# Four bodies per turn in the edge loops of a graph network, with sum banks rotating over body borders

### Which function is being tuned?

```python
# first block, for each of 4 layers, 4 relations (6250 nodes, 100000 edges, 256 columns)
h = jnp.einsum('ni,rio->rno', X, W)
msg = h[etype, src] * inv_deg[:, None]
agg = jax.ops.segment_sum(msg, dst, num_segments=X.shape[0])
out = agg + X @ root + bias
...
out = jax.nn.elu(out)
return out + X
```

### What was edited?

The loops over bodies of TensorE, ScalarE, GpSimd and VectorE go through a new helper that puts four bodies into one turn; bodies that are over (48 mod 4, 49 mod 4 or 47 mod 4) are written out ahead of the loop. SyncE's loops stay. The bank of a sum is no longer read from a fixed table of 17 entries but is the running number of the slot modulo 4, so that each sum waits for the add four slots earlier, also over the border of a body.

```diff
-SUM_BANKS = (4, 5, 6, 7, 4, 5, 6, 7, 4, 5, 6, 4, 5, 6, 4, 5, 6)
+SUM_SLOTS = 4
+AT_ONCE = 4
...
-    def sums(self, s):
-        return self.c.bank[SUM_BANKS[s]][:, 0:D]
+    def sums(self, s, phase):
+        return self.c.bank[4 + (s + phase * SLOTS) % SUM_SLOTS][:, 0:D]
...
-            before = max(k for k in range(s - SLOTS, s) if SUM_BANKS[k] == SUM_BANKS[s])
-            pe.wait_ge(self.added, n * SLOTS + (SLOTS + before + 1))
-            self.nc.tensor.matmul(self.sums(s), self.hot[:, s, :], self.msg[:, s, :], start=True, stop=True).then_inc(self.summed, 1)
+            pe.wait_ge(self.added, n * SLOTS + (SLOTS + s - SUM_SLOTS + 1))
+            self.nc.tensor.matmul(self.sums(s, phase), self.hot[:, s, :], self.msg[:, s, :], start=True, stop=True).then_inc(self.summed, 1)
             after(s)
+
+
+def each_body(eng, first, last, body):
+
+    n = (last - first) // AT_ONCE
+    for i in range(first, last - n * AT_ONCE):
+        body(i, i)
+    first = last - n * AT_ONCE
+    with eng.Fori(0, n) as g:
+        for j in range(AT_ONCE):
+            body(g * AT_ONCE + (first + j), first + j)
...
-                    with pe.Fori(1, NT) as i:
-                        edges.tensor(pe, i + l * NT, both(post.tensor(pe, i + l * NT), work.tensor(pe, i, True, True)))
+
+                    def body(i, phase):
+                        edges.tensor(pe, i + l * NT, phase + l * NT,
+                                     both(post.tensor(pe, i + l * NT), work.tensor(pe, i, True, True)))
+
+                    each_body(pe, 1, NT, body)
...
-                    with pool.Fori(0, NT) as i:
-                        edges.gpsimd(pool, i + l * NT, c.tabs[l % 2])
+                    each_body(pool, 0, NT, lambda i, phase: edges.gpsimd(pool, i + l * NT, c.tabs[l % 2]))
...
-                    with dve.Fori(1, NT) as i:
+
+                    def body(i, phase):
                         n = i + l * NT
                         tiles = body_tiles(dve, c, i)
-                        edges.vector(dve, tiles, n, both(post.vector(dve, n, tiles[SLOTS], work.cols),
-                                                         work.vector(dve, i, True, True)))
+                        edges.vector(dve, tiles, n, phase + l * NT,
+                                     both(post.vector(dve, n, tiles[SLOTS], work.cols), work.vector(dve, i, True, True)))
+
+                    each_body(dve, 1, NT, body)
```

More of the change, by code:

```diff
@@ L552, in begin_vector, with vector @@
             self.one_hot(0, u)
-    def vector(self, dve, tiles, n, after, last=False):
+    def vector(self, dve, tiles, n, phase, after, last=False):
         for h, (s0, w) in enumerate(HALVES):
@@ L562, in vector @@
                 at = self.c.agg[:, ds(t * D, D)]
-                self.nc.vector.tensor_tensor(at, at, self.sums(s), ALU.add).then_inc(self.added, 1)
+                self.nc.vector.tensor_tensor(at, at, self.sums(s, phase), ALU.add).then_inc(self.added, 1)
                 if not (last and h == 1):
@@ L570, in vector, with tensor @@
                 after(s)
-    def tensor(self, pe, n, after):
+    def tensor(self, pe, n, phase, after):
         for s in range(SLOTS):
@@ L1257, in _ @@
                     work.begin_tensor(pe)
-                    edges.tensor(pe, l * NT, work.tensor(pe, 0, True, False))
+                    edges.tensor(pe, l * NT, l * NT, work.tensor(pe, 0, True, False))
                     pe.wait_ge(s_w, (l + 2) * 64)
-                    with pe.Fori(1, NT) as i:
-                        edges.tensor(pe, i + l * NT, both(post.tensor(pe, i + l * NT), work.tensor(pe, i, True, True)))
+                    def body(i, phase):
+                        edges.tensor(pe, i + l * NT, phase + l * NT,
+                                     both(post.tensor(pe, i + l * NT), work.tensor(pe, i, True, True)))
+                    each_body(pe, 1, NT, body)
                     drain(both(post.tensor(pe, (l + 1) * NT), work.tensor(pe, NT, False, True)))
@@ L1265, in _, with last_body @@
                     pe.sem_inc(s_tabs, 1)
-                with pe.Fori(0, NT) as i:
-                    edges.tensor(pe, i + LASTL * NT, nothing)
+                def last_body(i, phase):
+                    edges.tensor(pe, i + LASTL * NT, phase + LASTL * NT, nothing)
+                each_body(pe, 0, NT, last_body)
             @block.scalar
@@ L1325, in _ @@
                         edges.scalar_hots(act, l * NT + 1, h)
-                    with act.Fori(1, NT) as i:
+                    def body(i, phase):
                         n = i + l * NT
@@ L1337, in _ @@
                         edges.scalar_hots(act, n + 1, 1)
+                    each_body(act, 1, NT, body)
                     t = ranked_tile(act, c, NT - 1)
@@ L1346, in _, with last_body @@
                     edges.scalar_hots(act, LASTL * NT + 1, h)
-                with act.Fori(1, NT - 1) as i:
+                def last_body(i, phase):
                     post.exponential(act, i + LASTL * NT)
@@ L1351, in _ @@
                         edges.scalar_hots(act, i + (LASTL * NT + 1), h)
+                each_body(act, 1, NT - 1, last_body)
                 for n in range(DEPTH * NT - 1, DEPTH * NT + 1):
@@ L1387, in _, with body @@
                     gate(dve, c)
-                    edges.vector(dve, body_tiles(dve, c, 0), l * NT, work.vector(dve, 0, True, False))
+                    edges.vector(dve, body_tiles(dve, c, 0), l * NT, l * NT, work.vector(dve, 0, True, False))
                     dve.wait_ge(s_vec, l * 48 + 96)
-                    with dve.Fori(1, NT) as i:
+                    def body(i, phase):
                         n = i + l * NT
                         tiles = body_tiles(dve, c, i)
-                        edges.vector(dve, tiles, n, both(post.vector(dve, n, tiles[SLOTS], work.cols),
-                                                         work.vector(dve, i, True, True)))
+                        edges.vector(dve, tiles, n, phase + l * NT,
+                                     both(post.vector(dve, n, tiles[SLOTS], work.cols), work.vector(dve, i, True, True)))
+                    each_body(dve, 1, NT, body)
                     t = ranked_tile(dve, c, NT - 1)
@@ L1399, in _, with last_body @@
                 gate(dve, c)
-                edges.vector(dve, body_tiles(dve, c, 0), LASTL * NT, nothing)
+                edges.vector(dve, body_tiles(dve, c, 0), LASTL * NT, LASTL * NT, nothing)
                 dve.wait_ge(s_vec, LASTL * 48 + 96)
-                with dve.Fori(1, NT - 1) as i:
+                def last_body(i, phase):
                     n = i + LASTL * NT
                     tiles = body_tiles(dve, c, i)
-                    edges.vector(dve, tiles, n, post.vector(dve, n, tiles[SLOTS], 1, last=True))
+                    edges.vector(dve, tiles, n, phase + LASTL * NT, post.vector(dve, n, tiles[SLOTS], 1, last=True))
+                each_body(dve, 1, NT - 1, last_body)
                 tiles = body_tiles(dve, c, NT - 1)
-                edges.vector(dve, tiles, DEPTH * NT - 1, post.vector(dve, DEPTH * NT - 1, tiles[SLOTS], 1, last=True), last=True)
+                edges.vector(dve, tiles, DEPTH * NT - 1, DEPTH * NT - 1, post.vector(dve, DEPTH * NT - 1, tiles[SLOTS], 1, last=True), last=True)
                 t = ranked_tile(dve, c, NT - 1)
@@ L1980, in _ @@
                 keys.begin_tensor(pe)
-                edges.tensor(pe, n0, keys.tensor(pe, 0, True, False))
-                with pe.Fori(1, NT) as i:
-                    edges.tensor(pe, i + n0, keys.tensor(pe, i, True, True))
+                edges.tensor(pe, n0, n0, keys.tensor(pe, 0, True, False))
+                each_body(pe, 1, NT, lambda i, phase: edges.tensor(pe, i + n0, phase + n0, keys.tensor(pe, i, True, True)))
                 drain(keys.tensor(pe, NT, False, True))
@@ L2010, in _ @@
                 gate(pool, c)
-                with pool.Fori(0, NT) as i:
-                    edges.gpsimd(pool, i + n0, c.tab1_d)
+                each_body(pool, 0, NT, lambda i, phase: edges.gpsimd(pool, i + n0, c.tab1_d))
             @block.vector
@@ L2020, in _ @@
                 edges.begin_vector(dve, n0)
[L2021 to L2024, removed]
+                edges.vector(dve, body_tiles(dve, c, 0), n0, n0, keys.vector(dve, 0, True, False))
+                each_body(dve, 1, NT - 1, lambda i, phase: edges.vector(
+                    dve, body_tiles(dve, c, i), i + n0, phase + n0, keys.vector(dve, i, True, True)))
+                edges.vector(dve, body_tiles(dve, c, NT - 1), n0 + NT - 1, n0 + NT - 1, keys.vector(dve, NT - 1, True, True), last=True)
                 drain(keys.vector(dve, NT, False, True))
```

### What did one profiled run look like?

The page is one execution under the profiler, slowest core; times in us unless marked ns, Lnnn a source line. Parts: engine busy times, 40 slices in busy tenths (PEclk is TensorE's granted clock), DMA queues, the critical chain, the costliest instruction groups (busy, mean ns, idle before and its releaser), DMA issues. The chain is left out here.

```text
span 8052.1 us, 109990 instructions
## 1 busy us (share of the span) xinstructions
PE 5894.4 (73%) x17886; PEld 3523.9 (44%) x17886; DVE 4263.1 (53%) x14584; ACT 2935.4 (36%) x8048; POOL 4220.3 (52%) x4288
## 2 busy tenths in 40 slices
PE   0487777778888877777778888787597777763398
PEld 0244444445554444554433333355344444442265
DVE  7215555557777756666656666422434666642412
ACT  0134444434444455555533333221022444421122
POOL 0017666657777766666667777300003777753211
PEclk9798888888889988888876566688698778776699
DMA  1444444444444444444443333200143333320000
GB/s 57 141 134 123 116 122 118 118 121 142 144 146 145 143 135 129 128 131 130 128 132 105 104 104 105 62 0 0 55 141 125 105 105 105 105 78 1 13 14 18
DMA packets 479013, 811.01 MB, mean 101 GB/s; under 512 B 88659, under 2 KB 343207, under 8 KB 478715
## 3 DMA queue, kind: packets, MB, share of 16 engines
q0 software_dynamic: 200480, 548.02, 24.0%
q1 hardware_dynamic: 278488, 262.51, 9.9%
HBM read 614.04 MB, written 196.16 MB: 101 GB/s over the span
## 5 line engine op out<-in xcount | busy, mean ns | idle before, releaser
L534 POOL DMA_INDIRECT gnn_msg<-tables,gnn_row_ring x4165 | 3997.5, 960 | 1977.3 <-issue 1593.4
L583 PE MATMUL bank<-gnn_msg,gnn_hot 128*128 128x256 f32 x8330 | 3230.0, 503 | 890.5 <-DVE sums L563 637.8
L583 PEld LDWEIGHTS bank<-gnn_msg,gnn_hot 128*128 128x128 f32 x8330 | 1756.4, 239 | 2319.0 <-DVE sums L563 1520.9
L563 DVE TENSOR_TENSOR sums<-sums,bank 128x256 f32 x4165 | 1749.5, 420 | 1925.0 <-PE bank L583 1167.4
L133 POOL TENSOR_TENSOR ve<-mv,eps 128x7 f32<-128x7 f32 x35 | 7.1, 204 | 1347.8 <-DVE mv L127 1198.4
L524 ACT ACTIVATE gnn_hot<-gnn_away,gnn_meta_ring 128x128 f32<-128x128 f32 x1568 | 645.9, 482 | 47.3 <-ACT gnn_meta_ring L515 0.8
L512 ACT ACTIVATE gnn_away<-iota,gnn_meta_ring 128x128 f32<-128x128 f32 x1960 | 625.5, 391 | 24.0 <-ACT gnn_meta_ring L502 0.2
L543 DVE TENSOR_SCALAR gnn_hot<-iota,gnn_meta_ring 128x128 f32<-128x128 f32 x1764 | 625.4, 355 | 0.5 <-ACT gnn_meta_ring L502 0.5
L688 PE MATMUL bank<-gnn_w,residual 128*128 128x512 f32 x1176 | 621.2, 611 | 0.0
L501 ACT COPY gnn_row_ring<-row 128x9 int32 (+1 forms) x490 | 95.5, 195 | 1016.7 <-PE bank L583 1004.8
L1777 PE MATMUL bank<-tables_w,sums 128*128 128x512 f32 x784 | 340.8, 597 | 6.4 <-ACTq L117 6.4
(11 more groups left out here) (392 smaller groups left out, 6663.7 us busy)
## 6 DMA issues: line engine op xcount, KB each, us to landing
tables<-residual SPq DMA_DIRECT2D x294, 256.0 KB
gnn_msg<-tables,gnn_row_ring POOLq DMA_INDIRECT x4165, 2.8
tables<-sums SPq DMA_DIRECT2D x98, 512.0 KB, 2.9
tables<-gnn_msg SPq DMA_DIRECT2D x98, 256.0 KB, 2.1
residual<-first_norm_columns SPq DMA_DIRECT2D x98, 128.0 KB, 3.1
first_norm<-state SPq DMA_DIRECT2D x1, 6272.0 KB, 21.7
first_rows<-residual SPq DMA_DIRECT2D x1, 6272.0 KB, 39.4
residual<-first_norm SPq DMA_DIRECT2D x49, 128.0 KB
```

Source lines behind the costliest of these rows:

```text
L534: self.nc.gpsimd.indirect_dma_start(out=self.msg[:, s0 + u, :], out_offset=None, in_=table, in_offset=bass.IndirectOffsetOnAxis(ap=self.ro ...
L563: self.nc.vector.tensor_tensor(at, at, self.sums(s), ALU.add).then_inc(self.added, 1)
L583: self.nc.tensor.matmul(self.sums(s), self.hot[:, s, :], self.msg[:, s, :], start=True, stop=True).then_inc(self.summed, 1)
```

### What were the times without the change?

| what | value |
| --- | --- |
| median of three runs | 8062.13 us |
| the profiled execution, its own time | 8053.96 us |
| the profiled execution, its span | 8052.1 us |
| TensorE busy | 5894.4 us (73%) |
| VectorE busy | 4263.1 us (53%) |
| GpSimd busy | 4220.3 us (52%) |
| ScalarE busy | 2935.4 us (36%) |
| indirect gathers on GpSimd | 4165, 960 ns each |
| idle time of GpSimd before them | 1977.3 us |

### Faster or slower?

The kernel needs nearly the same time, 0.40% more.

The changed kernel took 8094.38 us (median of 9 runs, 8074.10 to 8101.34), the kernel before beside it 8059.29 us (median of 9, 8050.45 to 8070.55). The ratio is 1.0040 with a 95% interval of 1.0030 to 1.0051: slower by 0.4%, about 35 us, where about 100 us less were forecast.

A forecast was written before the change was run, and what follows sets the result against it. GpSimd's issue paces layers 1 and 3; in layers 0 and 2 it waits on VectorE's late adds. Gain 145 us at borders, less 26 and 20, about 100 us: 7962 us, between 7890 and 8070.

The forecast's parts named there:

- the idle border was put down to the branch: VectorE's loop border, layers 0 and 2: removing three of four branches saves 2.0 us at about 72 borders, 145 us.
- mean of 4.26: VectorE's idleness at loop borders: 408.7 us at 96 borders, 4.26 us each, of which 2.24 us stays at inner borders.
- 1070 us for 49 bodies of layer 1: Layer 1's edge loop: some 21.6 us a body, set against 23.9 us in layer 0.
- Where the wait bites: Layers 0 and 2: GpSimd waits 264.3 us for its ring; in layers 1 and 3 shorter borders elsewhere bring nothing.
- the strongest way to the other side: Code refetched at returns, all engines: 3 us at 12 returns in three GpSimd-paced loops, 8170 us; chance of slower 0.12.
- term for the borders that stay: VectorE's remaining loop borders may all be long, 5.33 instead of 4.26 us, 24 times: 26 us back.
- rotation of banks: TensorE's sums: four ahead instead of three in a body's second half, but TensorE hardly waits for VectorE there: nothing.

### Why was the prediction wrong?

**The cause of the slower time is the fetch of VectorE's code.** The forecast was 7962 us; the changed kernel took 8094.4, the kernel before 8059.3. In the trace of the changed kernel VectorE's turn of four bodies has 474 to 555 instructions, and after each return to its top 3.5 to 4.1 us pass from the end of the branch to the next instruction (medians of the loops of layers 0, 1 and 2; 2.9 us in the two other loops); before the change it was 0.1 to 0.3 us. The DMA queue that brings VectorE's instructions moved 380 packets where it had moved 32, one of them in that gap at every return. With VectorE alone at four bodies the kernel took 8100.4 us, the whole loss; with all but VectorE at four, 8040.9 us; with VectorE at two and the others at four, 7998.8 us and 49 packets. The other engines' longer turns and the rotation of the banks cost nothing. Against the run with two bodies, VectorE's idle borders in layers 0, 1 and 2 add up to 33, 35 and 27 us more, and the layers took 31, 21 and 34 us longer.

The Trainium skill says the same in "Runtime: NRT & Kernel Launch", section "Instruction fetch mechanics": "A taken branch whose target isn't in the current 2-page window forces a DMA fetch of the target page before execution can continue — an ifetch stall." The trace agrees: a gap of 2.9 to 4.1 us at a return, with an 8 KB packet in it. The section gives 32 KiB or 512 instructions for most engines and four times that for TensorE. It agrees that TensorE's longer turn was spared, but a VectorE turn of 356 to 417 instructions (three bodies) was fetched at each return too, so 512 is no safe length here.

**The step that failed in the sum: the idle border was put down to the branch.** VectorE stood idle for 2.24 or 5.33 us at the border between two bodies. The prediction let a border without a branch keep 2.24 us, 2.0 us less than a mean of 4.26, and counted 145 us at 72 borders of layers 0 and 2. The border is the load of the 18 tile numbers into registers: 1.57 us in even bodies and 4.05 to 4.9 us in odd ones. A loop of four keeps both. Its inner borders have medians of 1.9 to 2.0 us and 5.1 to 5.2 us in those layers, 0.2 to 0.4 us less than before, which over 72 borders is some 20 us and not 145. The mean of 4.26 was misread as well: it holds only the borders that the view puts down to "issue", mostly long ones, while the row of the short border names TensorE's bank. The two lengths in turn make 3.8, by which the same step would have been 1.54 us a border and 111 us (an estimate). And 1070 us for 49 bodies of layer 1 are 21.8 us each, not 21.6; nothing hangs on that. The branch took 56 ns, and 0.2 us passed from it to the next instruction. The two lengths that took turns at one and the same branch, 2.24 and 5.33 us, were the sign: a branch does not know odd from even, the address of the load does. With the rows 20 words apart instead of 18, and nothing else changed, all loads took 1.57 us and the kernel 7935.2 us.

**Where the wait bites was right for shorter borders, and only in part for longer ones.** The sums of a half body end late in layers 0 and 2 because VectorE's first add is late, and GpSimd then waits for its ring of slot numbers; in layers 1 and 3 and in the second block's loop GpSimd's own pace was to cover the border. With the long loads gone, layers 0 and 2 took 60 and 68 us less from first to last gather, and GpSimd's wait for the ring fell from 264.3 to 163.8 us; layer 1 did not gain (1068.4 and 1075.1 us), layer 3 changed by 2 us, the second block's loop by 1. But layer 1 had little room for borders that grow: it took 14 us longer in the changed kernel and 31 us longer with three bodies per turn on VectorE. And layer 0 lost nothing by them: it took 1173.3 us before, 1172.2 in the changed kernel and 1167.6 with VectorE alone at four bodies, though its borders at the returns were as long as those of layer 2. Why is open.

**The step that turned the sign: the sum put the fetch of code at nothing.** The prediction named it as the strongest way to the other side, with a chance of 0.12: bodies four times as long no longer stay in an engine's instruction store, 3 us at each return of all engines, GpSimd too in the three loops that it paces, 8170 us. The mechanism and the 3 us are right: a border at a return grew by 2.7 to 3.3 us (medians of the five loops). The place is not: GpSimd's turn of four has 86 instructions and was not fetched again, nor were ScalarE's and TensorE's. It was VectorE's. The sum's own term for the borders that stay, 5.33 instead of 4.26 us, 24 times, 26 us back, was too small: in layers 0, 1 and 2 the eleven returns are all in odd bodies and their borders took 8.0, 8.6 and 8.2 us instead of 5.3, some 3 us each on 33 borders, about 100 us. Not all of it is on the path: between two runs that differ in VectorE's turn alone (one body or four, all other engines at four) lie 50 us, and 40 us where all other engines have one. No run had four bodies on VectorE without the fetch; the nearest, with two, gained 61.5 us.

**The rotation of banks was rightly put at nothing:** the changed kernel took 8091.3 us without it and 8094.4 us with it.

**What stays open.** With the other engines at four bodies, two bodies per turn on VectorE gained 42 us more than one, while VectorE's borders in layers 0, 1 and 2 shrank by only 6, 11 and 8 us between them; GpSimd's wait for its ring between 880 and 4400 us fell with it, from 251.2 to 209.8 us, but why was not isolated, nor how the other engines' longer turns bring their 20 us. VectorE's limit lies between 279 instructions in a turn (two bodies, layer 1, not fetched) and 356 (three bodies, layer 3, fetched at each return); where, and whether it hangs on where the loop starts in memory, was not tried. Nor was the change combined with the rows of 20 words.

### What carries over to other kernels?

Before a loop is unrolled to save its border, find out what the border is: look under the line of each register load, register operation and branch, for these are not counted as busy and show up only as "issue" between two instructions, or under the name of another engine, as the short borders did here. An idle time that alternates at one and the same place points to an address or a buffer, not to the loop. And watch the packets of the queue that brings instructions when a body grows: here 238 to 279 instructions of VectorE per turn were free, 356 to 417 and 474 to 555 cost some 3 us at each return, on the engine whose late adds held up the others.

### What was not expected of the hardware?

- The load of 18 words from SBUF into VectorE's registers took some 1.57 us from rows that start at multiples of 144 bytes, and at least 4.05 us from those 72 bytes further on. With rows of 80 bytes it took 1.57 us everywhere. The section "Instruction fetch mechanics" of the Trainium skill's page "Runtime: NRT & Kernel Launch" has register loads at about 200 ns a register, for loads that the page says come from HBM; by that 18 would take 3.6 us (an estimate from that page). Neither 1.57 nor 4.05 us from SBUF agrees.
- A return of VectorE's loop with its code fetched again left 2.9 to 4.1 us from the branch to the next instruction (medians of five loops), against 0.1 to 0.3 us without. Six packets of 8 KB came in each turn of four bodies, five in each turn of three; the one that the engine stood for started 0.9 to 2.7 us after the branch.
- TensorE with about 670 instructions in a turn paid nothing for its return, VectorE with 356 did.
